# Tree masks by GpSimd from a row store in DRAM, warm-up matmuls, sums kept in PSUM, and a new order, in an eight-core decoder kernel

### Which function is being tuned?

```python
x = _layernorm(x + attn0(x))                    # linear attention with rope
x = _layernorm(x + xattn0(x, ctx))              # 16-head cross attention, MLP
x = _layernorm(x + moe(x))                      # 8 experts, top 2
x = _layernorm(x + ssm(x))                      # selective scan, 16 states
x = _layernorm(x + xattn1(x, ctx))
x = _layernorm(x + tree_attention(x))

def _fff(x, node_w, node_b, w1, b1, w2, b2):    # three of them: q, k, v
    cur = 0
    for _ in range(DEPTH):                      # 4 levels, 16 leaves
        score = (x * node_w[cur]).sum(-1) + node_b[cur]
        cur = 2 * cur + 1 + (score >= 0)
    sel = one_hot(cur - N_NODES, N_LEAVES)
    hidden = relu(einsum('nd,ldh->lnh', x, w1) + b1[:, None, :]) * sel.T[:, :, None]
    return einsum('lnh,lho->no', hidden, w2) + sel @ b2

# ssm: dt = softplus(...) * (DT_MAX - DT_MIN) + DT_MIN;  barA = exp(dt * A)
# tree attention: softmax(q @ k.T / sqrt(128)) @ v
```

### What does the change do?

- Eight 128x128 fp32 matmuls on a zeroed tile run ahead of the first transposes.
- The mask matmuls of trees two and three (k from 8 to 23, both halves) are left out. The one-hot rows of the chosen leaf (selT) are stored to DRAM, loaded back by four transfers in which each leaf's row is repeated over its 64 partitions, and GpSimd multiplies each relu by them in place (tree_pick) before tree_leaves reads it. The pack of mask bits shrinks from 27 to 11 blocks of 128 columns.
- The sums ahead of the norms of the MLP, the scan, the second cross attention and the trees stay in the PSUM bank they came from. A cast of the top-k indices and one scaling step of dt are left out; the scale moves into scan_rates and a constant of ssm_dt.
- Packs are loaded in another order, and the orders of all engines are new.

```diff
+WARM = 8
...
-BITS = [("leafmask", NK * 128), ("leafmiss", 3 * 128)]
+BITS = [("leafmiss", 3 * 128), ("leafmask", NK * 128)]
+BITS_USED = (3 + CH) * 128
...
-            for p in ("heads", "mlp"):
+            def load_pack(p):
                 sp.dma_start(packs[p][:], t[p]).then_inc(pack_in[p], 16)
-            for i in range(2):
+
+            def load_experts(i):
                 es = slice(i * E // 2, (i + 1) * E // 2)
                 sp.dma_start(experts[:, :, es, :], t["experts"][:, :, es, :]).then_inc(expert_in[i], 16)
-            sp.dma_start(packs["scan"][:], t["scan"]).then_inc(pack_in["scan"], 16)
-            sp.dma_start(bits[:], t["bits"]).then_inc(bits_in, 16)
+
+            load_pack("heads"); load_experts(0); load_pack("mlp"); load_experts(1); load_pack("scan")
+            sp.dma_start(bits[:], t["bits"][:, 0:BITS_USED]).then_inc(bits_in, 16)
             sp.dma_start(trees[:], t["trees"]).then_inc(tree_in, 16)
+
+            def repeat_leaves(h):
+                sp.dma_start(leaves_out[h].rearrange("two f c t -> c two f t"), selT[h][0:LEAVES, 1:3, :])._wait_ge(sel_T[h], 2).then_inc(leaves_stored[h], 16)
+                for f in (1, 2):
+                    for two in range(2):
+                        rows = leaves_out[h][two, f - 1].rearrange("c t -> (c t)").unsqueeze(0).to_broadcast([LW, CH * T])
+                        part = sp.dma_start(picked[h][two * LW:(two + 1) * LW, (f - 1) * CH * T:f * CH * T], rows)
+                        if f == 1 and two == 0:
+                            part._wait_ge(leaves_stored[h], 16)
+                        part.then_inc((picked_in, picked_last)[f - 1][h], 16)
+
+            repeat_leaves(0); repeat_leaves(1)
...
+            def warm_up():
+
+                pe.wait_ge(warm_set, 1)
+                for _ in range(WARM):
+                    MM(cols(P[0][3], 0), cols(xo[0], 0), cols(xo[0], 0), start=True, stop=True)
...
-                m = MM(P[h][k % 2][:, 0:T], fw1[:, f, c, :], xT[h][:], start=True, stop=False)
+                m = MM(P[h][k % 2][:, 0:T], fw1[:, f, c, :], xT[h][:], start=True, stop=f > 0)
                 if k >= 2:
                     m._wait_ge((hid_act, hid_dve)[k % 2][h], k // 2)
+                if f > 0:
+                    m.then_inc(hid_ps[h], 1)
...
-                relus = (hid_act, hid_dve)[k % 2][h]
+                ready, count = ((hid_act, hid_dve)[k % 2][h], k // 2 + 1) if f == 0 else (hid_picked[h], k - CH + 1)
...
-            turn(0, 0); fill(0, 1, 0); fill(0, 1, 0); fill(0, 1, 0); fill(0, 1, 0); fill(0, 1, 0); attn0_qkv(0)
+            warm_up(); turn(0, 0); fill(0, 1, 0); fill(0, 1, 0); fill(0, 1, 0); fill(0, 1, 0); fill(0, 1, 0); attn0_qkv(0)
...
-            moe_experts(1, 2); moe_experts(1, 3); fill(0, 1, 0); fill(0, 1, 0); fill(0, 1, 0); fill(0, 1, 0)
-            fill(0, 1, 0); fill(0, 1, 0); fill(0, 1, 0); fill(0, 1, 0); turn(0, 4); fill(0, 0, 0); fill(0, 0, 0)
-            att_scores(0, 0); fill(0, 0, 0); fill(0, 0, 0); fill(0, 0, 0); turn(1, 3); att_turn(0, 0); ssm_in(1)
-            att_out(0, 0); ssm_rates(1, 0); ssm_inp(1); ssm_rates(1, 1); ssm_rates(1, 2); turn(0, 5)
...
+            ssm_gather(0, 1); moe_experts(1, 2); moe_experts(1, 3); ssm_turn(0); fill(0, 1, 0); fill(0, 1, 0)
+            fill(0, 1, 0); fill(0, 1, 0); fill(0, 1, 0); fill(0, 1, 0); fill(0, 1, 0); fill(0, 1, 0); fill(0, 1, 0)
+            fill(0, 1, 0); fill(0, 1, 0); fill(0, 1, 0); fill(0, 1, 0); fill(0, 1, 0); fill(0, 1, 0); fill(0, 1, 0)
+            fill(0, 1, 0); turn(0, 4); turn(1, 3); att_scores(0, 0); ssm_in(1); att_turn(0, 0); fill(0, 0, 0)
+            fill(0, 0, 0); att_out(0, 0); ssm_rates(1, 0); ssm_inp(1); ssm_rates(1, 1); ssm_rates(1, 2); turn(0, 5)
...
-            tree_mask(1, 22); tree_mask(1, 23); att_turn(1, 1); tree_leaves(1, 21); tree_leaves(1, 22)
-            tree_leaves(1, 23); att_out(0, 1); att_out(1, 1)
...
+            tree_leaves(1, 9); tree_leaves(1, 10); tree_leaves(1, 11); tree_hidden(1, 14); tree_hidden(1, 15)
+            tree_leaves(1, 12); tree_hidden(1, 16); tree_hidden(1, 17); tree_leaves(1, 13); tree_leaves(1, 14)
+            tree_leaves(1, 15); tree_leaves(1, 16); tree_hidden(1, 18); tree_hidden(1, 19); tree_leaves(0, 22)
+            tree_hidden(1, 20); tree_leaves(1, 17); tree_leaves(1, 18); tree_hidden(1, 21); att_turn(0, 1)
+            tree_leaves(0, 23); tree_hidden(1, 22); tree_hidden(1, 23); att_scores(1, 1); tree_leaves(1, 19)
+            tree_leaves(1, 20); tree_leaves(1, 21); tree_leaves(1, 22); att_out(0, 1); tree_leaves(1, 23)
+            att_turn(1, 1); fill(0, 0, 0); att_out(1, 1)
...
+            def warm_zero():
+
+                V.memset(xo[0][:], 0.0).then_inc(warm_set, 1)
...
-                                -1.0, None, ALU.mult)._wait_ge(arate_ready, 1).then_inc(scan_dve, 1)
+                                DT_MIN - DT_MAX, None, ALU.mult)._wait_ge(arate_ready, 1).then_inc(scan_dve, 1)
...
+            def summed(h, w):
+
+                return ln_r[h] if w in (0, 2) else P[h][{1: 1, 3: 0, 4: 0, 5: 2}[w]]
...
-                step(h, V.tensor_tensor(ln_r[h][:], P[h][1][:, 0:T], x1[h][:], ALU.add)._wait_ge(xattn_ps[h], 1))
+                step(h, V.tensor_tensor(P[h][1][:, 0:T], P[h][1][:, 0:T], x1[h][:], ALU.add)._wait_ge(xattn_ps[h], 1))
...
-            def moe_index_float(h):
-                step(h, V.tensor_copy(topf[h][:, :, 0:2], topi[h][:, :, 0:2])._wait_ge(lg_read[h], 1))
-
             def moe_one_hot(h):
                 step(h, V.tensor_tensor(oh[h][:, :, 0:2, :], iota.unsqueeze(1).unsqueeze(1).to_broadcast([128, G, 2, E]),
-                                        topf[h][:, :, 0:2].unsqueeze(3).to_broadcast([128, G, 2, E]), ALU.is_equal)._wait_ge(dve_step[h], steps[h]))
+                                        topi[h][:, :, 0:2].unsqueeze(3).to_broadcast([128, G, 2, E]), ALU.is_equal)._wait_ge(lg_read[h], 1))
...
-            def ssm_base(h):
-                step(h, V.tensor_scalar(dt[h], dt[h], DT_MAX - DT_MIN, DT_MIN, ALU.mult, ALU.add)._wait_ge(dve_step[h], steps[h]))
-
             def ssm_dt(h):
                 own(h)
-                V.scalar_tensor_tensor(dt[h], za[h], DT_MAX - DT_MIN, dt[h], ALU.mult, ALU.add)._wait_ge(sp_log[h], 1).then_inc(dt_ready[h], 1)
+                V.scalar_tensor_tensor(dt[h], dt[h], DT_MIN / (DT_MAX - DT_MIN), za[h], ALU.add, ALU.add)._wait_ge(sp_log[h], 1).then_inc(dt_ready[h], 1)
...
-                    i = V.scalar_tensor_tensor(cols(ln_r[h], b), cols(P[h][(0, 2)[w]], b), aden[h][:, G + b:G + b + 1],
+                    i = V.scalar_tensor_tensor(cols(P[h][(0, 2)[w]], b), cols(P[h][(0, 2)[w]], b), aden[h][:, G + b:G + b + 1],
...
+            def tree_pick(h, k):
+
+                f, c = divmod(k, CH)
+                if c == 0:
+                    pool.wait_ge((picked_in, picked_last)[f - 1][h], 32)
+                x = hid[h][k % 4]
+                Q.tensor_tensor(x, x, picked[h][:, (k - CH) * T:(k - CH + 1) * T], ALU.mult)._wait_ge((hid_act, hid_dve)[k % 2][h], k // 2 + 1).then_inc(hid_picked[h], 1)
```

More of the change, by code:

```diff
@@ L88, in decoder @@
         packs = {p: sb("pack_" + p, [128, sum(w for _, w in f)]) for p, f in PACKS.items()}
-        bits = sb("pack_bits", [128, sum(w for _, w in BITS)], U16)
+        bits = sb("pack_bits", [128, BITS_USED], U16)
         def const(name, rows=128):
@@ L155, in decoder @@
         h1T = halves("h1T", [128, 2, T])
-        top, topf = halves("top", [128, G, 8]), halves("topf", [128, G, 8])
+        top = halves("top", [128, G, 8])
         topi = halves("topi", [128, G, 8], U32)
@@ L172, in decoder @@
         amx, aden = halves("amx", [128, G]), halves("aden", [128, 2 * G])
+        picked = [p.bitcast(BF16) for p in pt_room]
+        leaves_out = [nc.dram_tensor(f"leaves_out{h}", (2, 2, CH, T), BF16).ap() for h in range(HALVES)]
         node_bits, selT = halves("node_bits", [128, T], BF16), halves("selT", [128, 3, T], BF16)
@@ L548, in tree_leaves @@
                         MM(bank[:, 0:T], cols(b2parts, f), selT[h][:, f, :], start=True, stop=False)._wait_ge(sel_T[h], f + 1)
-                    m = MM(bank[:, 0:T], fw2[:, f, c, :], x, start=False, stop=(c == CH - 1))._wait_ge(relus, k // 2 + 1)
+                    m = MM(bank[:, 0:T], fw2[:, f, c, :], x, start=False, stop=(c == CH - 1))._wait_ge(ready, count)
                 else:
@@ L558, in tree_leaves @@
                         if b == 0:
-                            m._wait_ge(relus, k // 2 + 1)
+                            m._wait_ge(ready, count)
                 m.then_inc(hid_used[h], 1)
-            turn(0, 0); fill(0, 1, 0); fill(0, 1, 0); fill(0, 1, 0); fill(0, 1, 0); fill(0, 1, 0); attn0_qkv(0)
+            warm_up(); turn(0, 0); fill(0, 1, 0); fill(0, 1, 0); fill(0, 1, 0); fill(0, 1, 0); fill(0, 1, 0); attn0_qkv(0)
             turn(1, 0); fill(0, 0, 0); attn0_qkv(1); attn0_kv(0); fill(0, 1, 0); attn0_mix(0); ctx_hk(0); ctx_hv(0)
```

(95 more changed lines are left out.)

113 lines of the change are left out of this document (11 added, 102 removed).

### Where does the old version spend its time?

How to read it: one execution, slowest core, us unless ns; L and a number is a source line. 1 busy time by engine, 2 the same in 40 slices (tenths; PEclk the granted TensorE clock), 3 DMA queues, 4 the chain that set the end, 5 groups by cost and what they waited for, 6 DMA issues and landing times.

```text
span 169.6 us, 3036 instructions; the slowest of 8 cores (167.3 to 169.6 us)
## 1 busy us (share of the span) xinstructions
PE 154.6 (91%) x1104; PEld 117.7 (69%) x1104; DVE 107.7 (64%) x279; ACT 65.6 (39%) x167; POOL 32.1 (19%) x42
## 2 busy tenths in 40 slices
PE   0798979999999998999799999999999999999970
PEld 0647966765795665887546788686878878888960
DVE  0069667788678998389999589696354231223263
ACT  3002632444325284755311574632343522314212
POOL 7200751000004000038620105860100000000000
PEclk9999999999999999999999999999999999999997
DMA  3999999970000000000000000000000000000002
GB/s 71 224 305 338 334 321 350 351 282 2 0 4 0 0 0 4 0 4 2 0 0 0 0 4 0 0 0 0 4 2 0 0 4 2 0 0 0 4 0 62
DMA packets 3054, 11.33 MB, mean 67 GB/s; under 512 B 256, under 2 KB 1792, under 8 KB 2400
## 3 DMA queue, kind: packets, MB, share of 16 engines
q1 hardware_dynamic: 3040, 11.14, 20.6%
HBM read 10.88 MB, written 0.26 MB: 66 GB/s over the span
## 4 chain that ended last, share of the span: by engine, by line
PE 65%; DVE 23%; issue 4%; ACT 2%; DMA 2%; DVEq 0%; SPq 0%
PE bank L531 12%; PE bank L549 8%; PE bank L341 7%; PE bank L447 5%; DVE ln_r L805 5%; DVE experts L839 5%; PE bank L557 4%; PE bank L367 3%; PE bank L354 3%; PE bank L395 3%; PE bank L538 3%; DMA pack_attn_in<-in_attn_in 2%; DVE ln_st L659 2%; DVE x L678 2%; PE bank L274 1%
## 5 line engine op out<-in xcount | busy, mean ns | idle before, releaser
L531 PE MATMUL bank<-xT,trees 128*128 128x256 f32 x96 | 27.2, 380 | 0.0
L878 DVE TENSOR_SCALAR experts<-bank,pack_scan 128x256 f32<-128x256 f32 x24 | 11.2, 478 | 22.6 <-PE bank L538 20.9
L1152 POOL TENSOR_TENSOR experts<-experts,pt 128x512 f32<-128x512 f32 x14 | 17.6, 1271 | 33.2 <-DVE experts L839 33.0
L1068 ACT ACTIVATE experts<-bank,pack_scan 128x256 f32<-128x256 f32 x24 | 11.2, 473 | 24.6 <-PE bank L538 24.6
L839 DVE TENSOR_TENSOR_SCAN experts<-experts,bank 128x512 f32<-128x512 f32 x16 | 18.7, 1204 | 1.5 <-PE bank L468 0.9
L531 PEld LDWEIGHTS bank<-xT,trees 128*128 128x128 f32 x96 | 16.3, 191 | 3.0
L549 PE MATMUL bank<-experts,trees 128*128 128x256 f32 x64 | 17.6, 381 | 0.0
L341 PE MATMUL bank<-kblk,qrow 128*128 128x512 f32 x32 | 16.2, 600 | 0.9 <-DVE qrow L733 0.9
L447 PE MATMUL bank<-pt,adecs 128*128 128x256 f32 x64 | 15.8, 384 | 0.2 <-DVE pt L822 0.2
L981 ACT ACTIVATE pt<-bank 128x512 f32<-128x512 f32 x16 | 9.5, 595 | 13.3 <-PE bank L354 11.1
L739 DVE TENSOR_REDUCE mx<-bank 128x4 f32<-128x512 f32 x16 | 11.0, 688 | 3.9 <-PE bank L341 3.8
(11 more groups left out here) (178 smaller groups left out, 263.9 us busy)
## 6 DMA issues: line engine op xcount, KB each, us to landing
experts<-in_experts SPq DMA_DIRECT2D x2, 2048.0 KB, 18.3
trees<-in_trees SPq DMA_DIRECT2D x1, 3072.0 KB, 30.4
pack_bits<-in_bits SPq DMA_DIRECT2D x1, 864.0 KB, 22.7
pack_heads<-in_heads SPq DMA_DIRECT2D x1, 643.5 KB, 7.4
pack_mlp<-in_mlp SPq DMA_DIRECT2D x1, 521.0 KB, 8.4
pack_scan<-in_scan SPq DMA_DIRECT2D x1, 333.5 KB, 21.0
xin<-in_x SPq DMA_DIRECT2D x2, 128.0 KB, 3.6
out<-xo SPq DMA_DIRECT2D x2, 128.0 KB, 1.8
```

Source lines behind the costliest of these rows:

```text
L531: m = MM(P[h][k % 2][:, 0:T], fw1[:, f, c, :], xT[h][:], start=True, stop=False)
L878: V.tensor_scalar(hid[h][k % 4], P[h][k % 2][:, 0:T], fb1[:, k:k + 1], 0.0, ALU.add, ALU.max)._wait_ge(hid_ps[h], k + 1).then_inc(hid_dve[ ...
L1068: A(hid[h][k % 4], P[h][k % 2][:, 0:T], ACT.Relu, bias=fb1[:, k:k + 1])._wait_ge(hid_ps[h], k + 1).then_inc(hid_act[h], 1)
L1152: Q.tensor_tensor(by_seq(hs[h][u % STATES], T), by_seq(hs[h][u % STATES], T), bc[h][:, T:2 * T].unsqueeze(1).to_broadcast([128, 2, T]), AL ...
```

### How long did it take before?

| | |
|---|---|
| time, median of 3 | 171.29 us (171.06 to 171.39) |
| the profiled execution | 171.27 us, span of its slowest core 169.6 us |
| spans of the cores | 167.3 to 169.6 us |
| PE busy | 154.6 us, 91% |
| DVE busy | 107.7 us, 64% |
| ACT busy | 65.6 us, 39% |
| POOL busy | 32.1 us, 19% |
| HBM read | 10.88 MB, nearly all in the first quarter |
| chain that ended last | PE 65%, DVE 23%, issue 4%, ACT 2%, DMA 2% |

### What was expected?

TensorE, busy throughout the windows read in the trees, was taken to bound the end. Terms: 171.3 - 3.5 (masks) + 0.7 (stalls) - 1.3 (warm-up) - 1.0 (VectorE, order) = 166.2 us, 8 times in 10 between 163.3 and 169.2 us.

### Faster or slower?

Run time went down by 4.4%.

The changed kernel takes 163.84 us (163.50 to 164.03) against 171.34 us before: 7.5 us or 4.4% less, ratio 0.9564, 95% interval 0.9543 to 0.9584. The forecast was 166.2 us with a range of 163.3 to 169.2 us.

What follows compares the result with a forecast made beforehand.

Steps and rivals of the forecast that it cites:

- What bounds the kernel: TensorE's work in the trees: From 100 us on, TensorE is busy throughout the windows read, so what is taken from it there comes off the end.
- 32 masks at 0.11 us give 3.5 us: In the trees, the next matmul starts 0.11 us after a mask, so removing 32 masks saves 3.5 us.
- 0.7 us lost to GpSimd and the loads: In the trees, 0.7 us allowed for stalls, with GpSimd barely keeping pace and half 1's reload less far ahead.
- The slower side: GpSimd does not keep pace, 174 us at 1.2 us for a multiply: In the trees, 32 multiplies at 1.2 us each hold TensorE some 8 us, giving 174 us; slower had chance 0.10.
- Warm-up: 1.3 us of at most 2.5 us: At the start, eight matmuls during the first load bring TensorE's faster stretch forward, saving 1.3 us, 2.5 us at most.
- The prediction compared 0.64 us with 0.46 us: At the start, four 384-column matmul instructions take 0.64 us each, the next two 0.46 us: TensorE slower until about 10 us.
- The bound of 2.5 us: At the start, the most the warm-up can save: half of the 5 us from the first transpose.
- The loads, which were to take the rest back: Behind the start, loads then become due, so only 1.3 us of at most 2.5 us was counted.
- The dropped VectorE operations and the new order: 1.0 us: Over both halves, the dropped cast (0.17 us), the dropped scaling and the new order together save 1.0 us.
- The sums in PSUM count as nothing: Keeping the sums in PSUM was counted as no change in time.

### Why was the prediction right, and which terms were off?

The time fell from 171.34 to 163.84 us, where 166.2 us was forecast, within a range of 163.3 to 169.2 us: inside, but only 0.5 us above its lower end. The main cause is the 32 mask matmuls that TensorE no longer does in the trees, where it is never idle: with them back in place of GpSimd's multiplies, and nothing else changed, the kernel took 167.30 us, 3.5 us more (3.2 us by ratio, each kernel taken against the kernel before). The rest is three parts of about 1.5 us each: without the eight warm-up matmuls it took 165.49 us, with the order of before up to the trees 165.39 us, with the sums ahead of the norms in SBUF 165.24 us. By ratio the four parts are 3.2 + 1.5 + 1.6 + 1.6 = 7.9 us, against 7.5 us measured for all together; the intervals of the ratios, some 0.4 to 0.8 us each way, would cover the difference.

The traces are finer. From the transposes behind the first norm of half 0 to the end of the span, the medians of the eight cores are these, and the cores of a kernel differ by at most 0.2 us:

```
kernel                                             us       against the changed kernel
changed                                            143.12
before                                             149.30   +6.18
changed, 32 masks back                             146.62   +3.50
changed, order of before up to the trees           144.93   +1.81
changed, sums in SBUF                              144.19   +1.07
changed, sums in SBUF, cast and scaling back       144.33   +1.21
changed, no warm-up                                143.00   -0.12
```

The masks, the order and VectorE's parts add up to 3.50 + 1.81 + 1.21 = 6.52 us, 0.34 us more than the 6.18 us of all together, on cores that agree to 0.2 us: the order and VectorE's parts overlap a little, and the parts are not quite a sum. Ahead of that stretch the slowest core gains 1.3 us, the warm-up's share less what the new order costs there (between the two halves' first transposes and the first norm the order of before was 0.4 us quicker).

- *What bounds the kernel: TensorE's work in the trees.* Right. From 98 to 156 us TensorE was busy for 58.00 of 58 us, and 60.00 of 60 us from 98 to 158 us with the masks back.
- *32 masks at 0.11 us give 3.5 us.* Right by the right reading: the step from one matmul's start to the next, not the busy time, where a mask counts 0.27 us and 32 of them 8.7 us. That the total agrees to 0.1 us is in part luck. In the trees themselves the masks were worth 3.17 us (60.89 against 57.72 us), 0.10 us each; another 0.33 us lie behind TensorE's last products, most of it behind the last store, and no run shows what causes them.
- *0.7 us lost to GpSimd and the loads.* Not lost. In the changed kernel's list of waits TensorE never waits for GpSimd, and GpSimd's multiplies wait for ScalarE and VectorE (13.2 and 8.5 us in all) and for no DMA. A multiply takes 0.67 us where 0.73 us was put in from a like operation, below the 0.87 us that TensorE needs for a chunk.
- *The slower side: GpSimd does not keep pace, 174 us at 1.2 us for a multiply.* The mechanism is real: with every multiply done twice, 1.38 us for a chunk, the kernel took 178.52 us, about 1 us of the added 14.7 us by a lower clock as TensorE waited. It did not come about, as one multiply fits under TensorE's 0.87 us. A multiply of 1.2 us itself was not tried.
- *Warm-up: 1.3 us of at most 2.5 us.* The mechanism was right, the size a little low: 1.65 us (1.5 us by ratio). Without it the four 384-column instructions take 0.64 us each, with it 0.32 us. The prediction compared 0.64 us with 0.46 us, half of a 0.91 us row of two. That row was cut by the end of its window (whole, it is four instructions in 1.56 us) and holds the tail of its last matmul; from start to start TensorE steps by 0.64 us or by 0.32 us. The bound of 2.5 us was not reached because the change of speed still came late: from the first transpose to the first 384-column instruction TensorE took 2.16 us with the warm-up and 2.58 us without it. The loads, which were to take the rest back, took nothing. The gain is one of the slowest core above all, 1.7 us in the span against some 0.75 us for the median core. The Trainium skill's page "TensorE: Matmul & The Clock Gate", in its section "Part 1: The HAM clock gate (the "warmup" mystery)", says that an idle array's clock is halved until it has been busy for a time; by that rule the trace agrees, with 0.64 against 0.32 us.
- *The dropped VectorE operations and the new order: 1.0 us.* Too small, and with the wrong split. The order up to the trees alone is 1.55 us. The cast and the scaling step are next to nothing: putting them back beside the sums left the time at 165.23 us, where the sums alone gave 165.24 us, and by the traces they cost 0.14 us.
- *The sums in PSUM count as nothing.* This is the step that failed. They are worth 1.4 us (1.6 us by ratio, 1.07 us by the traces), and not by the duration of VectorE's own steps, which went up, from 343 to 402 ns for a normalizing step. A step from SBUF to SBUF that met a GpSimd multiply did not end before it: one pair took 1.53 us, against 0.71 us from PSUM beside a like multiply. With the sums in SBUF three such meetings stand on every core, with steps of 1.35, 1.29 and 0.70 us where 0.34 us is usual; from PSUM there is none. TensorE falls behind by 0.36 us after the first of them, by 0.73 us after the second and by 0.21 us in the trees, where the third stands. The Trainium skill's page "SBUF — State Buffer", section "SBUF: two separate sides", says that VectorE in a 2-port mode and GpSimd take one shared pair of ports by an exclusive lock, for a whole instruction; "VectorE: DVE Perf Modes" of the Trainium skill, section "Why PSUM operands drop a tier", adds that a PSUM operand rules that mode out. The two timelines agree with both. The kernel before had a like pair, by its timelines of VectorE and GpSimd, and it could have been read there:

```profile
80.64 1.53 DVE L678 TENSOR_SCALAR x<-ln_r,ln_mv,ln_rs 128x128 f32<-128x128 f32 x2
80.81 1.28 POOL L1152 TENSOR_TENSOR experts<-experts,pt 128x512 f32<-128x512 f32 x1 [0.84 <-DVE experts L839]
```

So the forecast was 2.4 us too long: 0.7 us of stalls that did not come, 0.3 us of warm-up, and, as what is left, some 1.4 us for the sums in PSUM and the order together. All three errors go the same way. What stays open is which swaps of the early order carry its 1.55 us. The order inside the trees is worth next to nothing: with the masks back in the new order they take 60.89 us from the transposes ahead of them to the last products of the attention, against 61.05 us before.

### What carries over to other kernels?

Where one engine is never idle, count what is taken from it by the step from start to start in the timeline, and the helper's new work by its time for one unit against the bounding engine's time for one: 0.67 us under 0.87 us made TensorE wait for nothing, 1.38 us cost 14.7 us (about 1 us of it by the clock). Before calling a move from SBUF to PSUM neutral, look for VectorE rows far above their group's median beside a GpSimd row; in the kernel before, a normalizing step with a median of 344 ns and a maximum of 1292 ns was the sign. And where the metric is the slowest of eight cores, compare a stretch that is the same on all of them: here it told parts of 0.1 us apart, where the times scatter by 0.5 us.

### What did the runs show of the hardware that was not expected?

- A fp32 tensor_scalar step of VectorE from SBUF to SBUF waited out a GpSimd multiply (up to 1348 ns on the slowest core, for 343 ns of work); the same step from PSUM never took over 414 ns on any core of the changed kernel.
- The granted clock reads 1.00, the level of 2.4 GHz, in the window of 5.0 to 10.5 us of the kernel without warm-up, although its matmuls there step by twice their later time, as at 1.2 GHz. The trace of that core holds no record of the clock before 11.1 us, and the column shows 1.00 where there is none. Its first record begins where the steps shorten: at 11.1 us there, at 10.2 us in the kernel before, at 6.9 us in the changed one. At the start the speed has to be read from the steps, not from that column.
- That moment differs from core to core of one execution: 8.3 to 11.1 us without the warm-up, 4.5 to 6.9 us with it. From the transposes behind the first norm on, the cores of a kernel keep step within 0.2 us; only with every GpSimd multiply done twice, where five of eight cores lost the clock for a time, do they differ by 1.2 us.
- Rows from DRAM repeated over 64 partitions, 256 KB a transfer, landed 4.7 us after their issue in the median, four in a row in the middle of the trees, and neither TensorE nor GpSimd waited for them.
